# A new order for the fill of stage one of a gated cross-attention and FFN kernel, with constant rows by ScalarE and GpSimd

## What was changed

The fill (batches 0 and 1, and the start of batch 2) is written out in an order of its own on GpSimd, ScalarE, VectorE and TensorE, and the loops start at batch 1. The constant row is copied from PSUM by ScalarE and biased by GpSimd, instead of one VectorE addition; the last two batches keep the addition. In the value product, tiles 0 and 1 are multiplied first, then the next batch's rank terms run, then the constant rows of all four tiles are entered, then tiles 2 and 3 follow. The Gram product goes tile by tile with all heads, and waits for the first two additions of the batch two before. GpSimd scales the exponentials in two operations of 512 columns instead of eight of 128. The projection bias comes to all partitions by a transfer instead of a matmul, and the transfers of w1 stand later in the queue. Each of batches 1 to 5 takes two maxima of w1 instead of one. The diff, cut:

```diff
             return 16 * (b // 2) + 16
+        def scalar_rows(b):
+            return 2 * b + 2 if b <= 2 else 4 * b - 2
         def wait(eng, semaphore, n):
             if n > 0:
...
             load_x(2)
+            sp.dma_start(bpt, rows[:, 2 * D:3 * D].to_broadcast([P, D])).then_inc(b2_in, 16)
             load_cT(0)
-            load_w1(0)
-            load_w1(1)
             load_k(2)
             load_x(3)
             load_cT(1)
-            load_w1(2)
+            load_w1(0)
+            load_w1(1)
             for b in range(2, B):
                 if b + 1 < B:
                     load_k(b + 1)
                 if b + 2 < B:
                     load_x(b + 2)
                 load_cT(b)
-                if b == 2:
-                    load_w1(3)
+                if b < 4:
+                    load_w1(b)
             for q in range(PIECES):
                 load_w2(q)
...
             def rstd_x(b):
                 pool.wait_ge(aggr_done, 4 * b + 4)
-                wait(pool, q_done, 4 * b)
+                if b > 0:
+                    pool.wait_ge(q_done, scalar_rows(b - 1))
+                    pool.wait_ge(qv_done, 2 * min(b, 2))
+                if b > 2:
+                    pool.wait_ge(qp_done, 2)
                 nc.gpsimd.tensor_scalar(ve1[:, :], mv[:, :, 1], EPS, 1.0, ALU.add, ALU.mult).then_inc(ln_step, 1)
                 nc.gpsimd.tensor_scalar(nmean1[:, :], mv[:, :, 0], -1.0, 1.0, ALU.mult, ALU.mult).then_inc(ln_step, 1)
                 pool.wait_ge(ln_step, 3 * b + 2)
...
                 wait(pool, sk_done, b)
-                if b == 1:
-                    pool.wait_ge(q_done, 4 * b + 4)
...
-                    nc.gpsimd.tensor_scalar(E_sb[:, j, :], E_sb[:, j, :], rw[:, j:j + 1], 1.0,
-                                            ALU.mult, ALU.mult).then_inc(en_done, 1)
+                for g in range(2):
+                    E = E_sb[:, NH * g:NH * g + NH, :]
+                    factors = rw[:, NH * g:NH * g + NH].rearrange("p (h e) -> p h e", e=1).to_broadcast([P, NH, P])
+                    nc.gpsimd.tensor_tensor(E, E, factors, ALU.mult).then_inc(en_done, NH)
+            def constant_bias(b):
+                pool.wait_ge(scaled, 2 * NH + 3)
+                pool.wait_ge(copied_c, b + 1)
+                nc.gpsimd.tensor_tensor(c_sb, c_sb, bpt, ALU.add).then_inc(row_done, 1)
+            def normalise(b, tiles):
+                pool.wait_ge(nmr_done, b + 1)
+                pool.wait_ge(g_done, b - 1)
+                for i in tiles:
+                    nc.gpsimd.tensor_scalar(q_sb[b % 2][:, i].rearrange("p h d -> p (h d)"), X[:, b, i, :], rstd1[:, i:i + 1],
+                                            nmr1[:, i:i + 1], ALU.mult, ALU.add).then_inc(qp_done, 1)
             def rstd_out(b):
                 if b < B - 1:
...
             pool.wait_ge(consts, 9)
-            for b in range(-2, B + 1):
+            rstd_x(0)
+            key_sum(0)
+            rstd_x(1)
+            key_sum(1)
+            pool.wait_ge(en_done, 8)
+            key_sum(2)
+            constant_bias(0)
+            rstd_x(2)
+            normalise(2, range(2, NT))
+            weighted(1)
+            for b in range(1, B + 1):
                 if b + 2 < B:
                     rstd_x(b + 2)
                 if b == B - 2:
...
                         nc.gpsimd.tensor_scalar(y_first[:, i].rearrange("p k d -> p (k d)"), X[:, 0, i, :],
                                                 nmean[:, i:i + 1], rstd[:, i:i + 1], ALU.add, ALU.mult).then_inc(yf_done, 1)
-                if 1 <= b < B - 1:
+                if b < B - 1:
                     key_rows(b + 1)
+                if b < B - 2:
+                    constant_bias(b)
                 if b + 2 < B:
                     key_sum(b + 2)
-                if 1 <= b < B - 1:
+                if b < B - 1:
                     rstd_out(b - 1)
...
                     nc.scalar.activation(out[:, i, :], X[:, b, i, :], ACT.Square, bias=nmean[:, t:t + 1],
                                          accum_out=ssq[:, t:t + 1]).then_inc(sq_done, 1)
-            def weights_out(b):
+            def constant_copy(b):
+                act.wait_ge(c_done, b + 1)
+                wait(act, o_done, 4 * b)
+                nc.scalar.activation(c_sb, psC, ACT.Copy).then_inc(copied_c, 1)
+            def weights_out(b, sets=range(2)):
                 act.wait_ge(t_done, b + 1)
                 wait(act, c_done, b)
-                for g in range(2):
+                for g in sets:
                     nc.scalar.activation(Tn_sb[:, NH * g:NH * g + NH, :], psT[:, NH * g:NH * g + NH, :],
                                          ACT.Copy).then_inc(tn_done, 1)
...
-                for i in range(NT if b > 1 else 2):
+                for i in range(NT if b > 2 else 2):
                     nc.scalar.activation(q_sb[b % 2][:, i].rearrange("p h d -> p (h d)"), X[:, b, i, :], ACT.Identity,
                                          scale=rstd1[:, i:i + 1], bias=nmr1[:, i:i + 1]).then_inc(q_done, 1)
-            def exponentials(b):
+            def exponentials(b, heads=range(2 * NH)):
                 wait(act, t_done, b)
                 wait(act, rz_done, b)
-                for j in range(2 * NH):
+                for j in heads:
                     act.wait_ge(s_done, 8 * b + j + 1)
                     nc.scalar.activation(E_sb[:, j, :], S_sb[:, j, :], ACT.Exp, scale=-1.0, bias=nb[:, j:j + 1],
                                          accum_out=Z[:, j:j + 1]).then_inc(exp_done, 1)
...
-            act.wait_ge(spread_done, 3)
-            nc.scalar.activation(bpt, psC, ACT.Copy, scale=tg[:, 0:1]).then_inc(scaled, 1)
-            for b in range(B):
+            left_rows(0)
+            normalise(1)
+            exponentials(0)
+            act.wait_ge(b2_in, 16)
+            act.wait_ge(tanh_ready, 1)
+            nc.scalar.activation(bpt, bpt, ACT.Copy, scale=tg[:, 0:1]).then_inc(scaled, 1)
+            weights_out(0, range(1))
+            left_rows(1)
+            weights_out(0, range(1, 2))
+            local_out(0)
+            exponentials(1, range(2))
+            constant_copy(0)
+            exponentials(1, range(2, 2 * NH))
+            normalise(2)
+            squares(0, range(NT))
+            for b in range(1, B):
                 weights_out(b)
-                if 1 <= b < B - 1:
+                if b < B - 2:
+                    local_out(b)
+                if b < B - 1:
                     key_copy(b + 1)
-                if b + 1 < B:
                     left_rows(b + 1)
-                local_out(b)
+                if b < B - 2:
+                    constant_copy(b)
+                else:
+                    local_out(b)
                 if b + 2 < B:
                     normalise(b + 2)
                 if b + 1 < B:
...
             statistics(0)
             weight_constants()
-            normalise(0)
+            normalise(0, range(2, NT))
             statistics(1)
             dve.wait_ge(blocks_in, 32)
-            for b in range(-1, B):
-                if 1 <= b and b + 2 < B:
+            key_rows(0)
+            columns(0)
+            products(0)
+            normalise(1, range(2, 3))
+            scores(0)
+            normalise(1, range(3, NT))
+            half_weighted(0)
+            half_weighted(1)
+            columns(1)
+            key_rows(1)
+            products(1)
+            tile_statistics(2, range(1))
+            value_weights(0)
+            scores(1)
+            tile_statistics(2, range(1, NT))
+            joined_statistics(2)
+            add_product(0, range(NT - 1))
+            reciprocals(1)
+            add_product(0, range(NT - 1, NT))
+            for b in range(1, B):
+                if b + 2 < B:
                     statistics(b + 2)
                 if b == B - 2:
                     w1_max(range(10, 16))
                 if b + 1 < B:
                     columns(b + 1)
                     products(b + 1)
-                if 1 <= b < B - 2:
-                    w1_max([b + 4])
+                if b < B - 2:
+                    w1_max([2 * b - 2])
+                    value_weights(b)
                 if b == B - 2:
                     dve.wait_ge(w1_step, 4 * NH)
                     V.tensor_reduce(W1MAX, w1max, AX.X, ALU.max).then_inc(w1_step, 1)
-                if 1 <= b < B - 1:
+                if b < B - 1:
                     largest_square(b - 1)
-                if b == -1:
-                    key_rows(0)
-                    normalise(1)
-                if b == 0:
-                    tile_statistics(2, range(2, 4))
-                    key_rows(1)
-                    joined_statistics(2)
-                    w1_max([0])
+                if b < B - 2:
+                    w1_max([2 * b - 1])
                 if b == B - 1:
                     largest_of_tiles(b - 1, range(NT - 1))
                     value_weights(b)
                     constant_row(b)
```

(138 more changed lines are left out.)

## What the kernel has to compute

```python
def _layernorm(x, axis=-1, eps=1e-05):
    m = jnp.mean(x, axis=axis, keepdims=True)
    v = jnp.var(x, axis=axis, keepdims=True)
    return (x - m) / jnp.sqrt(v + eps)

# x, ctx: (8, 512, 512) f32; 4 heads of 128 channels; hidden 2048
def _channel_attention(qm, km, vm, scale):          # q, k, v to (b, head, d, n)
    ...
    scores = jnp.einsum('bhdn,bhen->bhde', qh, kh) * scale
    attn = jax.nn.softmax(scores, axis=-1)
    out = jnp.einsum('bhde,bhen->bhdn', attn, vh)
    return out.transpose(0, 3, 1, 2).reshape(b, n, c)

def _L0_xattn_ref(q, k, v, wqg, bqg, wkg, bkg, wvg, bvg, wql, bql, wkl, bkl, wvl, bvl, wp, bp):
    scale = IN_FEATURES ** (-0.5)
    att_global = _channel_attention(q * wqg + bqg, k * wkg + bkg, v * wvg + bvg, scale)
    att_local = _channel_attention(q * wql + bql, k * wkl + bkl, v * wvl + bvl, scale)
    return 2.0 * (att_global + att_local) * wp + bp

def _quant_per_tensor(x):
    scale = jnp.maximum(jnp.max(jnp.abs(x)), MIN_RANGE) / QP
    return (round(x / scale), scale)

def _qlinear(x2d, w, b):
    xq, sx = _quant_per_tensor(x2d)
    wq, sw = _quant_per_tensor(w)
    return (jnp.matmul(xq, wq.T) + b[None, :]) * (sw * sx)

x = x + jnp.tanh(g_xattn[0]) * _L0_xattn_ref(_layernorm(x), ctx, ctx, ...)
x = x + jnp.tanh(g_ffn[0]) * _qlinear(gelu(_qlinear(_layernorm(x), w1, b1)), w2, b2)
```

## The kernel as it stood

| what | value |
|---|---|
| time, median of 3 | 364.02 us (lowest 363.95) |
| time of the profiled execution: its span | 361.8 us |
| TensorE busy | 349.2 us, 97% of the span |
| VectorE busy | 323.6 us, 89% |
| ScalarE busy | 287.1 us, 79% |
| GpSimd busy | 148.9 us, 41% |
| granted TensorE clock, mean | 0.994 |
| bytes moved | 88.97 MB, mean 246 GB/s |

### One profiled run, no edit

The page is one execution under the profiler, slowest core; times in us unless marked ns, Lnnn a source line. Parts: engine busy times, 40 slices in busy tenths (PEclk is TensorE's granted clock), DMA queues, the critical chain, the costliest instruction groups (busy, mean ns, idle before and its releaser), DMA issues.

```text
span 361.8 us, 6566 instructions
## 1 busy us (share of the span) xinstructions
PE 349.2 (97%) x2360; PEld 237.2 (66%) x2360; DVE 323.6 (89%) x618; ACT 287.1 (79%) x493; POOL 148.9 (41%) x202
## 2 busy tenths in 40 slices
PE   8989989999999998999999999999999999999995
PEld 2656767887886885554434444444548888888884
DVE  3599999999999978999996967988779999999996
ACT  1376879889886975879789898989799999999520
POOL 2645578778789791069637246540000000000000
PEclk9899999999999999999999999999999999999999
DMA  7999998576312363767679992300292999995226
GB/s 225 371 407 403 395 322 280 200 221 224 119 18 101 119 218 130 321 261 311 285 296 364 339 402 97 111 5 3 101 391 84 361 419 423 427 423 220 89 117 234
DMA packets 25843, 88.97 MB, mean 246 GB/s; under 512 B 2449, under 2 KB 14225, under 8 KB 17362
## 3 DMA queue, kind: packets, MB, share of 16 engines
q1 hardware_dynamic: 25152, 88.09, 64.0%
q10 hardware_dynamic: 658, 0.46, 0.5%
HBM read 57.08 MB, written 31.46 MB: 245 GB/s over the span
## 4 chain that ended last, share of the span: by engine, by line
PE 63%; DVE 19%; ACT 8%; POOL 5%; issue 4%; DVEq 0%; ACTq 0%; POOLq 0%
PE PS L1565 20%; PE PS L1520 15%; PE PS L1395 6%; PE PS L1334 6%; DVE hmax L1112 6%; ACT ring L767 5%; PE PS L1518 4%; PE PS L1319 3%; DVE hmax L897 2%; PE PS L1376 2%; PE PS L1343 2%; DVE ring L1081 2%; PE PS L1355 2%; POOL ring L533 2%; POOL w1q L535 1%
## 5 line engine op out<-in xcount | busy, mean ns | idle before, releaser
L747 ACT ACTIVATE ring<-PS,bias,sc 128x512 f32<-128x512 f32 x128 | 98.9, 779 | 16.5 <-PE PS L1518 4.5
L1112 DVE TENSOR_REDUCE hmax<-ring 128x1 f32<-128x2048 f32 x30 | 66.5, 2271 | 2.7 <-ACT ring L747 2.7
L767 ACT ACTIVATE ring<-ring,sc 128x2048 int16<-128x2048 f32 x29 | 55.6, 1987 | 0.0
L1520 PE MATMUL PS<-mid,w1q 128*128 128x512 bf16 x256 | 55.4, 379 | 0.0
L1518 PE MATMUL PS<-mid,w1q 128*128 128x512 bf16 x244 | 53.7, 379 | 0.5 <-DVE mid L1099 0.5
L1520 PEld LDWEIGHTS PS<-mid,w1q 128*128 128x128 bf16 x256 | 25.0, 98 | 30.2
L1518 PEld LDWEIGHTS PS<-mid,w1q 128*128 128x128 bf16 x244 | 23.6, 98 | 28.8 <-ACT ring L747 0.9
L1565 PE MATMUL PS<-w2q,ring 128*128 128x256 f16 x336 | 39.0, 273 | 0.0
L1242 DVE SCALAR_TENSOR_TENSOR X<-PS,sc,X 128x512 f32<-128x512 f32 x48 | 35.6, 753 | 0.0
L1565 PEld LDWEIGHTS PS<-w2q,ring 128*128 128x128 f16 x336 | 32.9, 98 | 4.0
L1395 PEld LDWEIGHTS PS<-w2q,ring 128*128 128x128 f32 x256 | 29.2, 192 | 6.7 <-issue 6.7
(11 more groups left out here) (157 smaller groups left out, 634.6 us busy)
## 6 DMA issues: line engine op xcount, KB each, us to landing
spilled_hidden<-ring SPq DMA_DIRECT2D x20, 1024.0 KB, 4.5
ring<-spilled_hidden SPq DMA_DIRECT2D x20, 1024.0 KB, 8.7
ring<-in_ctxT SPq DMA_DIRECT2D x8, 1024.0 KB, 4.8
ring<-in_ctx SPq DMA_DIRECT2D x8, 896.0 KB, 9.1
X<-in_x SPq DMA_DIRECT2D x7, 1024.0 KB, 9.5
out<-X SPq DMA_DIRECT2D x7, 1024.0 KB, 9.3
ring<-in_w1T SPq DMA_DIRECT2D x4, 1024.0 KB, 13.1
ring<-in_w2T SPq DMA_DIRECT2D x8, 512.0 KB, 3.5
```

Of the source, the lines that this page charges most:

```text
L747: nc.scalar.activation(ring[:, s * CH + c, (h % CH) * N:(h % CH + 1) * N], PS[:, hidden_bank(s, h), :], ACT.Gelu, scale=SC1, bias=bias1[:, ...
L767: nc.scalar.activation(ring16[:, s * CH + c, 0:CW], ring[:, s * CH + c, :], ACT.Copy, scale=ISH).then_inc(hy_done, n)
L1112: V.tensor_reduce(hmax[:, bass.ds(CH * g + c, 1)], ring[:, s * CH + c, :], AX.X, ALU.max, apply_absolute_value=True).then_inc(hm_done, 1)
L1520: mm = nc.tensor.matmul(hidden.rearrange("p (i t w) -> p i t w", i=NT, t=NT), w, turned_block(g, k), start=(k == 0), stop=(k == NH - 1))
```

## Timing with the edit

Run time stayed within half a per cent, up by 0.28%.

The changed kernel takes 365.19 us (median of 11 runs) where the kernel before takes 364.09 us (median of 11): a ratio of 1.0028, 95% interval 1.0016 to 1.0040, so the change is about 1.1 us slower by the medians and 1.0 by the ratio. One of the eleven executions of the kernel before took 510.05 us, in a slow state that the ratio leaves out; the other ten lie between 363.5 and 364.8 us. The profiled execution has a span of 362.6 us against 361.8. The eleven times lie in two groups, five from 363.7 to 364.8 us and six from 365.2 to 366.1; the profiled execution is of the lower group, and its 0.8 us are what the traces can account for.

A forecast was written before the change was run, and what follows sets the result against it. The prediction took TensorE to set the pace in stage one; fill, loop and last two batches summed as 364.0 - 2.9 + 1.5 + 0.4 = 363.0 us. It gave no range, only a strongest slower way ending at 367 us.

The forecast's parts named there:

- What bounds the stage: Stage one, from the fourth batch on: TensorE busy 13.45 us in a period of 13.45, VectorE 13.04; no matmul saved.
- what the fill wins: Fill, third to fourth Gram product: 9.9 us of matmuls without a wait instead of 12.7, a gain of 2.9 us.
- The loss in the loop: Steady periods: the Gram product waits for two additions behind the later rank terms, 0.3 us in each of five, 1.5 us.
- The end of stage one: Last two batches: row terms behind two tiles delay the seventh batch's additions by about 0.8 us; 0.4 us of loss taken.
- The eighth batch: Last batch of stage one: row terms behind the first two tiles win about as much as the seventh loses, about 0.8 us.
- The constant row on ScalarE and GpSimd: Moving the constant row off VectorE, with a maximum of w1 in its place, was called neutral.
- The slower way that was named: Six periods: later scores, exponentials and scaling reach the weight transposes about 1 us too late; 367 us with the fill's gain.

## Afterwards

### Why the prediction was wrong

The change makes the kernel about 1.1 us slower, 365.19 against 364.09 us; 363.0 us, a gain of 1 us, was predicted. The main cause: the new order in the fill wins 2.8 us, but the loop behind it gives 1.75 us back, and the last batches of stage one give back 1.9, of which 1.4 come from the row terms (the matmuls that enter the constant row into the output tiles) standing behind two tiles in the seventh batch. That makes -2.82 + 1.75 + 1.87 = +0.80 us, the difference of the two traces; the other 0.3 us of the medians stays open. With these row terms alone put first again, the kernel took 363.07 us, 0.9977 of the kernel before: faster.

- **What bounds the stage, and what the fill wins: right, with some luck.** TensorE was busy throughout the old period of 13.45 us, and no matmul was saved. The fill was said to win 2.9 us from the third Gram product to the fourth (by its own figures, 12.7 less 9.9 us, 2.8). That stretch fell from 16.27 to 13.88 us, with the first loss of the loop, 0.44 us, already in it; without that loss 2.83 us are won. GpSimd's scaling starts at 37.38 us instead of 39.49, and the transposes behind it no longer wait. That the fourth Gram product starts just 2.82 us earlier (50.31 against 53.13) is luck: the third starts 0.43 us earlier (36.43 against 36.86), which was put at nothing, and makes up for that loss.
- **The loss in the loop: right mechanism, too small.** The rank terms run two tiles later, scores and two additions follow them, and the Gram product waits for the second addition. The forecast was 0.3 us in each of five periods, 1.5 us; the wait is 0.29 us, but a period grew from 13.45 to 13.89, so five lose 2.2. The step that was missing is the restart: on the chain the Gram product behind the wait takes 3.81 us where it takes 3.57 without one, so a stop costs 0.24 us beside its own length. Some 0.08 us are won among rank terms, row terms and tiles, where rank and row terms run interleaved. Over the four periods between the fourth and the last Gram product that is 1.75 us; the first of the five is in the stretch of the fill above. With the rank terms ahead of the tiles the Gram product had no wait in these periods and took 3.57 to 3.58 us again, in four runs.
- **The end of stage one: the step that failed.** The prediction took 0.4 us for the last two batches: the row terms behind the first two tiles would delay the seventh batch's additions by 0.8 us, and the eighth would win about as much back. The traces show 1.87 us: 1.39 from the row terms in the seventh batch and 0.60 from VectorE, less 0.12 in the eighth. That is the way from 1.07 us ahead at the last Gram product to 0.80 behind at the scale of stage two. The row terms used to run in a gap, while TensorE waited for the joined matrix (the one that the tiles are multiplied with); behind two tiles they stand on the path, with those tiles, to the first addition, which came 3.11 us behind the start of the tiles instead of 1.43. That delays the reciprocals, the scaled exponentials and GpSimd's quantising of w1 by 1.39 us. With the row terms alone put first again, the reciprocals came 1.38 us earlier against the last Gram product; two further runs that differ in these row terms alone, both with the rank terms ahead of the tiles, took 368.92 and 367.28 us, 1.64 us apart.
- **The eighth batch: almost nothing won.** Its tiles start earlier, but its first two additions also wait for the row terms: from the scaling to the first addition 8.34 us now, 8.49 before. The later additions do end earlier, but ScalarE's four squares start behind the first one and follow each other every 0.94 us, before and now, so that doesn't help.
- **VectorE in the seventh batch, not in the sum.** Its six maxima of w1 start behind the last addition of the batch before, 1.28 us behind the start of the last Gram product, where it was 0.65. So the columns that wait behind them come forward by 0.44 us only, while TensorE is 1.07 us ahead: 0.60 us lost up to the first tile. This term is read from the two traces; no run tested it by itself.
- **The constant row on ScalarE and GpSimd: neutral, as said.** VectorE's busy time per period fell from 13.04 to 12.77 us, and no wait of TensorE for that row appears in a steady period.
- **The slower way that was named** (scaled exponentials too late for the transposes in every period, 367 us) did not happen: GpSimd's two wide operations take 2.04 us where the eight took 2.84, and the transposes follow the Gram product without a wait.

Putting the rank terms back is no cure as the kernel stands. With that edit alone it took 368.92 us, since GpSimd's key rows, which the rank terms need, come too late for them. With the loop's whole order of before, but the constant rows still entered behind two tiles, and the seventh batch's row terms first, it took 362.41 us, with a period of 13.82 us and TensorE never idle in it: there the matmuls over 32 rows alternate with those over 128 twice in a batch instead of once, and that costs 0.38 us. Its last Gram product started at 105.82 us, as in the changed kernel (105.85). The Trainium skill's page "TensorEngine Tiling (Array Packing)", section Key Properties, states that a change of the tiling mode drains TensorE. The trace agrees with that direction, at about 0.2 us for each change here; that it is a drain, and not something else at the border of such blocks, was not tested by itself.

Open: the six of eleven executions of the changed kernel that take some 1.4 us longer than the others; no trace was taken of one.

### What to carry to other kernels

Work that fills a gap costs nothing where it stands; before it is moved behind something, see in each part of the kernel (first, steady and last iterations) whether the gap is there. A forecast for the steady loop doesn't hold for the last iterations, where the next stage waits for results and not for throughput. And count what a short wait costs with the restart: here 0.29 us of waiting were 0.53 us of period.

### What the runs showed of the hardware that was not expected

A float32 Gram product of 32 matmuls takes 3.57 us on the chain when it follows other matmuls without a gap and 3.81 behind a wait of 0.29 us, at the same granted clock of 1.00; behind a wait of 0.07 us, at the third Gram product, it takes 3.81 as well. Sixteen matmuls of a value product take 1.79 us behind others over 128 rows, and 1.98 behind row terms over 32. Four rank terms and eight row terms in a row take 1.98 us (1.12 + 0.86), and 1.91 to 1.92 where the trace shows them interleaved.
